# First pass in whole float32 products on both halves of TensorE, row sums shared between two passes, second and third pass in groups of two

**Profile.** One profiled execution on the slowest core, in us unless ns is written; L12 is line 12 of the kernel. 1 busy time (PEld: TensorE's weight loads), 2 busy tenths in 40 slices (PEclk: granted clock), 3 DMA queues, 4 the chain that ended last, 5 costly groups with the idle time before them and its releaser, 6 DMA issues. The chain is left out here.

```text
span 3083.4 us, 29992 instructions
## 1 busy us (share of the span) xinstructions
PE 2987.4 (97%) x11137; PEld 1613.2 (52%) x11137; DVE 1728.5 (56%) x2685; ACT 1658.0 (54%) x1181; POOL 108.6 (4%) x183
## 2 busy tenths in 40 slices
PE   8999999999999999999999999999999999987887
PEld 4666665544445555555545555555546666642223
DVE  8767788897856545444444454555457777720000
ACT  2344433210036666666646554544447888877776
POOL 1000000000000000000000000000000000000000
PEclk9999999999999999999999999999999999999999
DMA  9899898888855565555555555555567889899997
GB/s 361 343 351 348 330 333 329 318 300 300 302 203 201 211 224 202 216 209 208 208 196 204 197 209 201 208 204 208 203 231 291 338 339 349 338 386 420 421 420 323
DMA packets 124063, 862.10 MB, mean 280 GB/s; under 512 B 15437, under 2 KB 15886, under 8 KB 21518
## 3 DMA queue, kind: packets, MB, share of 16 engines
q1 hardware_dynamic: 115200, 838.91, 72.7%
q0 software_dynamic: 6912, 18.88, 1.6%
q10 hardware_dynamic: 1806, 2.39, 0.2%
HBM read 851.74 MB, written 8.39 MB: 279 GB/s over the span
## 5 line engine op out<-in xcount | busy, mean ns | idle before, releaser
L809 ACT ACTIVATE adj<-adj 128x2048 f32<-128x2048 f32 x528 | 1001.7, 1909 | 531.0 <-PE ps L585 450.6
L957 DVE TENSOR_TENSOR lo<-adj,hi 128x1536 fp32r<-128x1536 f32 (+1 forms) x562 | 915.7, 1633 | 632.9 <-ACT hi L816 591.7
L585 PE MATMUL ps<-adj,h_whole 128*128 128x512 f32 (+1 forms) x2112 | 1089.9, 606 | 0.9 <-ACT adj L809 0.6
L585 PE MATMUL ps<-hi,h 128*128 128x512 f32 (+1 forms) x3108 | 1030.7, 464 | 2.7 <-ACT hi L816 2.6
L585 PE MATMUL ps<-adj,h_one 128*64 128x512 f32 x2448 | 805.7, 610 | 59.5 <-ACT adj L809 59.5
L816 ACT ACTIVATE hi<-adj 128x1536 fp32r<-128x1536 f32 (+1 forms) x428 | 577.4, 1349 | 398.0 <-PE ps L585 330.0
L585 PEld LDWEIGHTS ps<-hi,h 128*128 128x128 f32 (+1 forms) x3108 | 597.6, 193 | 354.2 <-issue 247.1
L585 PEld LDWEIGHTS ps<-adj,h_whole 128*128 128x128 f32 (+1 forms) x2112 | 338.8, 172 | 302.6 <-issue 283.0
L585 PEld LDWEIGHTS ps<-adj,h_one 128*64 128x64 f32 x2448 | 207.0, 138 | 492.4 <-issue 335.6
L585 PE MATMUL ps<-lo,h 128*128 128x512 f32 (+1 forms) x1554 | 456.7, 397 | 2.6 <-DVE lo L957 0.8
L585 PE MATMUL ps<-adj,h_raw 128*128 128x512 f32 (+1 forms) x780 | 362.6, 596 | 14.7 <-DVE h L901 14.7
(11 more groups left out here) (97 smaller groups left out, 897.4 us busy)
## 6 DMA issues: line engine op xcount, KB each, us to landing
adj<-adj_in SPq DMA_DIRECT2D x800, 1024.0 KB, 4.9
x_s<-xb POOLq DMA_DIRECT2D x48, 128.0 KB, 3.6
xb<-x_s POOLq DMA_DIRECT2D x48, 128.0 KB, 3.6
xb<-x_in POOLq DMA_DIRECT2D x32, 128.0 KB, 5.2
u<-u_in ACTq DMA_DIRECT2D x8, 256.0 KB, 7.1
out<-xb POOLq DMA_DIRECT2D x16, 128.0 KB, 5.4
wide<-wide_in ACTq DMA_DIRECT2D x1, 96.0 KB
w<-w_in ACTq DMA_DIRECT2D x1, 64.0 KB
```

The costliest lines, as they stand in the source:

```text
L585: return nc.tensor.matmul(out, st, moving, start=start, stop=False, skip_group_check=True)
L809: nc.scalar.activation(adj[:, slot, :, :], adj[:, slot, :, :], ACT.Square).then_inc(squared, 1)
L957: nc.vector.tensor_tensor(lo[:, z % NH, 0:ph.tiles, :], adj[:, slot, 0:ph.tiles, :], hi[:, z % NH, 0:ph.tiles, :].bitcast(F32), ALU.subtra ...
```

**Starting point.**

| what | before |
| --- | --- |
| profiled execution, time / its span | 3085.31 us / 3083.4 us |
| TensorE busy | 2987.4 us (97%) |
| VectorE busy | 1728.5 us (56%) |
| ScalarE busy | 1658.0 us (54%) |
| first matmul of a turn of pass 2, 3, 4 starts at | 874.9, 1585.3, 2308.8 us |
| last matmul of a turn of pass 4 starts at | 2728.2 us |
| `lo<-adj,hi` of three pieces, VectorE, median | 1758 ns |
| `total<-total,adj`, 128x1024, VectorE, mean | 1221 and 1225 ns, 105 each |
| `adj<-adj` square, ScalarE, mean | 1909 ns |

**Task.**

```python
h = relu(layernorm(x)); x = x + adj @ (h * (u >= 0.1) / 0.9)
h = relu(layernorm(x)); deg = max(sum(adj, axis=1), 1)
x = x + relu(concat([h, (adj @ h) / deg]) @ W.T)
h = relu(layernorm(x)); x = x + (1 - 0.1*h - 0.01*sum(h * (adj @ h), axis=1))
h = relu(layernorm(x)); w = adj * adj
y = (w @ h) @ W0.T + b0; y = (w @ y) @ W1.T + b1; y = (w @ y) @ W2.T + b2
x = x + y
```

**Modification.**

- Pass 1: no block is split any more. A lone block is four float32 products of 64 columns, alternately on the two halves; a paired block is eight, each piece on the left half with this pass's factor and on the right half with the next one's. The 64-column factors are no longer parted into hi and lo for pass 1, and no column of ones is kept.
- The row sums of `adj` are made by VectorE alone, four additions of 128x512 per block (three for the first of a row). For each off-diagonal block above the second diagonal `summed_in` says whether it is summed when pass 1 or when pass 2 has it; 186 blocks are summed in pass 1, 70 in pass 2. Small matmuls (`degree_sums`) turn the sums, once per row and pass, and the degree is finished in pass 2 where pass 2 has a share.
- Passes 2 and 3: the order of the phases is by groups of two blocks: the plain products of both, then the squares (the last square of a group goes into the next group). A diagonal block, which uses the left half alone, is put together with a half block of another visit, which then uses the right half alone, and their products alternate.

```diff
@@ -49,20 +51,27 @@
 PACES = ((2, 2, 4, 2.0), (2, 2, 4, 1.0), (1, 1, 3, 1.0), (1, 1, 2, 1.0), (1, 1, 2, 0.5), (1, 1, 2, 0.34), (0, 0, 1, 0.5),
          (0, 0, 1, 0.25), (0, 0, 0, 0.0))
 LATER4 = (2, 3, 5)
-PAIRED_FIRST = 1
-LAST_SPLIT_ROW = 11
 RELEASE_US = 7.0
 LATENCY = {1: 10.0, 2: 16.0, 3: 7.0, 4: 6.0}
 PAIRED_US = {2: 5.2, 3: 5.2, 4: 2.95}
 DIAGONAL_US = {2: 3.4, 3: 5.7, 4: 3.4}
 BANKS_OF_ROW = {2: (1, 1), 3: (2, 0), 4: (1, 0)}
 
+GROUP = 2
+
+
+def summed_in(r, j):
+
+    return 2 if j >= r + 2 and (j - r) % 3 else 1
+
 
...
-    def __init__(self, s, r, j, paired, whole=False):
-        self.s, self.r, self.j, self.paired, self.whole = s, r, j, paired, whole
+    def __init__(self, s, r, j, paired):
+        self.s, self.r, self.j, self.paired = s, r, j, paired
+        self.sums = s in (1, 2) and s == summed_in(r, j)
+        self.first_sum = self.last_sum = False
         self.plain = s in (1, 2, 3)
         self.square = s >= 3 or s == 2 and paired
...
@@ -71,11 +80,14 @@
 class Phase:
 
 
-    def __init__(self, n, visit, squared):
+    def __init__(self, n, visit, squared, mate=None):
+        self.mate, self.mate_squared = mate or (None, False)
+        self.parts = [(visit, squared)] + ([mate] if mate else [])
         self.n, self.visit, self.squared = n, visit, squared
         self.halves = (visit.s, squared) in HALVES
-        self.unsplit = visit.whole or self.halves or visit.s in (2, 3) and not visit.paired
+        self.unsplit = visit.s == 1 or self.halves or visit.s in (2, 3) and not visit.paired
         self.joined = []
+        self.diagonal = self.unsplit and visit.s > 1 and not self.halves
         self.split_no = None
         self.opens = []
...
+    def _narrow(self, lones, diagonals):
+
+        for k, (v, squared) in enumerate(lones):
+            self._add(v, squared, diagonals[k] if k < len(diagonals) else None)
+        for v, squared in diagonals[len(lones):]:
+            self._add(v, squared)
 
     def _phases(self):
         self.phases = []
-        held = None
         for v in self.visits:
-            if held and v.s > 3:
-                self._add(held, True)
-                held = None
-            if v.plain:
+            if v.s == 1:
                 self._add(v, False)
-            if held:
-                self._add(held, True)
-                held = None
-            if v.square:
-                if v.s > 3:
-                    self._add(v, True)
+        for s in (2, 3):
+            visits = [v for v in self.visits if v.s == s]
+            held, diagonals = [], []
+            for k in range(0, len(visits), GROUP):
+                group = visits[k:k + GROUP]
+                plains = [(v, False) for v in group]
+                squares = held + [(v, True) for v in group[:-1] if v.square]
+                held = [(v, True) for v in group[-1:] if v.square]
+                if s == 2:
+                    for v, squared in plains:
+                        if v.paired:
+                            self._add(v, squared)
+                    self._narrow(squares, [part for part in plains if not part[0].paired])
                 else:
-                    held = v
-        if held:
-            self._add(held, True)
+                    self._narrow(plains, diagonals)
+                    diagonals = []
+                    for v, squared in squares:
+                        if v.paired or v.r == ORDER[s][0]:
+                            self._add(v, squared)
+                        else:
+                            diagonals.append((v, squared))
+            if s == 2:
+                self._narrow(held, [])
+            else:
+                self._narrow(sorted(held + diagonals, key=lambda part: not part[0].paired), [])
+        for v in self.visits:
+            if v.s > 3:
+                self._add(v, True)
+        self.sum_ends = []
+        sums = [v for ph in self.phases for v, squared in ph.parts if v.sums and not squared]
+        for v in sums:
+            row = [u for u in sums if (u.s, u.r) == (v.s, v.r)]
+            v.first_sum, v.last_sum = v is row[0], v is row[-1]
+            if v.last_sum:
+                self.sum_ends.append((v.s, v.r))
+        for n, (s, r) in enumerate(end for end in self.sum_ends if end[0] == 2):
+            self.row(s, r).sums_no = n
         self.splits = []
         for ph in self.phases:
             if not ph.unsplit:
                 ph.split_no = len(self.splits)
                 self.splits.append(ph)
-        for ph in self.phases:
-            v = ph.visit
-            if v.ends_row and (v.s != 2 or not ph.squared):
-                self.row(v.s, v.r).final = ph.n
-            if ph.squared or v.ends_row:
-                self.row(v.s, v.r).final_square = ph.n
+        for v in self.visits:
+            w = self.row(v.s, v.r)
+            w.final = max(w.final or 0, v.phases[0 if v.s == 2 else -1].n)
+            w.final_square = max(w.final_square or 0, v.phases[-1].n)
 
...
             def half_block(ph, w):
+
+
+
 
                 v = ph.visit
                 slot, slot_whole = HALVES[v.s, ph.squared]
-                plain_or_square(ph)
+                plain_or_square(ph, v, ph.squared)
+                if ph.mate:
+                    plain_or_square(ph, ph.mate, ph.mate_squared)
+                opens = not ph.mate and any((row, name) == (w, ph.bank_name) for row, name, _ in ph.opens)
                 for k in range(TB):
-                    half = k % 2
-                    st = h_one[:, v.j * SPLIT + k, slot, :, 0] if k < SPLIT else h_whole[:, v.j, slot_whole, :, 0]
+                    if ph.mate:
+                        own_product(ph.mate, plan.row(ph.mate.s, ph.mate.r).bank["pair"], k)
+                    half = 1 if ph.mate else k % 2
+                    st = h_one[:, v.j * SPLIT + k, slot, :, 0] if k < SPLIT else h_whole[:, v.j, slot_whole, :]
                     last = product(ps[half * D:(half + 1) * D, w.bank[ph.bank_name], :], st,
-                                   adj[:, v.q % NA, k, :], k < 2 and bool(ph.opens))
+                                   adj[:, v.q % NA, k, :], k < 2 and opens)
                 last.then_inc(mm, 1)
 
...
+            def own_product(v, bank, k):
+
+                if k == SPLIT:
+                    st = h_whole[:, v.j, OWN[v.s], :]
+                elif v.s == 2:
+                    st = h_raw[:, v.j * SPLIT + k, 2, 1, :]
+                else:
+                    st = h_one[:, v.j * SPLIT + k, 0, :, 0]
+                return product(ps[0:D, bank, :], st, adj[:, v.q % NA, k, :])
+
             def diagonal_block(ph, w):
+                plain_or_square(ph, ph.visit, ph.squared)
+                for k in range(TB):
+                    last = own_product(ph.visit, w.bank[ph.bank_name], k)
+                last.then_inc(mm, 1)
+
...
+            def first_block(ph, w):
 
                 v = ph.visit
-                plain_or_square(ph)
-                if ph.opens:
-                    clear(ps[:, w.bank[ph.bank_name], :])
+                opens = any((row, name) == (w, ph.bank_name) for row, name, _ in ph.opens)
+                plain_or_square(ph, v, False)
                 for k in range(TB):
-                    if k == SPLIT:
-                        st = h_whole[:, v.j, OWN[v.s], :, 0]
-                    elif v.s == 2:
-                        st = h_raw[:, v.j * SPLIT + k, 2, 1, :]
-                    else:
-                        st = h_one[:, v.j * SPLIT + k, 0, :, 0]
-                    last = product(ps[0:D, w.bank[ph.bank_name], :], st, adj[:, v.q % NA, k, :])
-                last.then_inc(mm, 1)
-
...
+            def degree_sums(r, out, at):
+                for k in range(TB):
+                    last = nc.tensor.matmul(out[:, at + k:at + k + 1], total[:, r % NT, k * P:(k + 1) * P], ones[:, 0:1],
+                                            start=True, stop=True)
+                return last
 
...
             def prepare(ph):
+                if not ph.unsplit:
+                    split(ph)
+                for v, squares in ph.parts:
+                    if v.sums and not squares:
+                        presum(v)
+
+            def split(ph):
                 v, slot = ph.visit, ph.visit.q % NA
-                if v.whole and v.paired:
-                    presum(ph)
-                if ph.unsplit:
-                    return
                 z = ph.split_no
                 if ph.hi_by_dve:
                     dve.wait_ge(squared, ph.square)
@@ -956,24 +1033,24 @@
                     dve.wait_ge(mm, plan.splits[z - NH].n + 1)
                 nc.vector.tensor_tensor(lo[:, z % NH, 0:ph.tiles, :], adj[:, slot, 0:ph.tiles, :],
                                         hi[:, z % NH, 0:ph.tiles, :].bitcast(F32), ALU.subtract).then_inc(lo_done, 1)
-                if v.s == 1 and v.paired:
-                    presum(ph)
-
-            def presum(ph):
-
-                v, slot = ph.visit, ph.visit.q % NA
```

(150 more changed lines are left out.)

105 lines of the change are left out of this document (51 added, 54 removed).

**Forecast.** TensorE was taken to bound the kernel up to the end of pass 3, with the DMA close behind in pass 1. The sum was 3085 - 90 - 55 - 35 + 15 = 2920 us, range 2865 to 2985.

**Effect.** Change in run time: -4.0%.

The changed kernel takes 2960.57 us, median of 4 runs (2958.53 to 2962.75), against 3084.86 us (3083.07 to 3085.21): a ratio of 0.9598, interval 0.9582 to 0.9615, or 124 us less. The forecast was 2920 us, in a range of 2865 to 2985. Its profiled execution took 2958.53 us, its span 2956.7 us.

A forecast was written before the change was run, and what follows sets the result against it.

The forecast's parts named there:

- Pass 1: First pass: TensorE's work falls to 665 us, loads take over for most of it; 775 us against some 865, minus 90 us.
- what is given back: Small matmuls for the degree and VectorE's 70 sums in pass 2: give back 15 us.
- no tighter than before: VectorE in pass 1: row sums cost 465 us, against some 257 us of sums and 250 us of lo before.
- Diagonal blocks, put together with half blocks: Passes 2 and 3: a diagonal block (3.4 us) absorbs a half block of 1.87 us, 31 times, minus 55 us.
- Groups of two: Passes 2 and 3: fewer changes of kind save roughly 0.15 us on each of 240 paired blocks, minus 35 us.
- Passes 4 and 5: The last two passes: claimed not to move.
- The rival: Passes 1 and 2: sums hold adj slots, delay lo and row chains, TensorE starves; near 3120 us; slower given 0.04.

**Why the prediction was right, and where its terms were off.**

The forecast was 2920 us, 165 us less than before; measured were 2960.57 us, 124 us less. The direction, the range and the order of the terms held. The sum was 41 us too hopeful: three gains were set too high, by 14, 12 and 19 us, and what is given back 4 us too high.

**The main cause.** The 136 lone blocks of the first pass take 1.72 us of TensorE instead of 2.95, because their four float32 products of 64 columns run two at a time, on the left and the right half of the array. In a pass that TensorE had filled (856 of 875 us) this frees it so far that the loads set the pace of the front, at 420 GB/s instead of 350. With these blocks put on the left half alone, everything else as changed but for some 12 us of clears, pass 1 ended at 945.8 us instead of 798.9, and the kernel took 3107.6 us, more than the 3084.8 us of the old one. With only the new first pass and its row sums, and the old order of passes 2 and 3, the kernel took 3018.7 us: 65 us of the 123 us by which the change shortens it. The Trainium skill, TensorE: Matmul & The Clock Gate, section "Part 3: Packing small matmuls — row/col tiling", says that matmuls at different tile positions of the array run concurrently. The trace agrees: two records of 0.59 us each start 0.01 us apart (at 408.85 and 408.86), and the next pair follows 0.43 us later.

**Pass 1: 90 us forecast, 76 measured. The step that failed is that VectorE's row sums would cost nothing, because VectorE would be "no tighter than before".** Its total is indeed lower (645 us against 689), and until 780 us the queue of the loads waited less for it than before: 81.9 us for sums, against 116.5 us for lo parts and sums. But before, TensorE was full and such waits cost nothing; now it is done with a lone block in 1.72 us and has no work in reserve. With the additions left out, pass 1 ended at 775.8 us, 23 us earlier; with 70 more blocks summed there it ended at 958.0 us, and the queue of the loads waited 380 us for sums. The sums cost in two ways. They hold a block's slot: between 20 and 60 us, with VectorE busy 36 of 40 us, the loads ran at 360 and 329 GB/s, and at 415 and 418 without the additions. And they stand in VectorE's order before the work on a finished row: TensorE stood still before nine turns of rows, up to 3.1 us each and 14.9 us in all, and without the additions not at all. With all sums in pass 1, TensorE's waits for VectorE's work on the rows (106 us, not counting 12.5 us at the start that all these kernels have) were twice those for loads (51 us). An addition of 128x512 took 692 ns, 2.77 us a block, where about 2.5 had been forecast. By the Trainium skill, VectorE: DVE Perf Modes, section "The TRN2 errata — SBUF-src ops pay a fixed extra latency per instruction", a float32 addition of two tensors takes (N + 151)/0.96 ns: 691 ns at 512 elements. The traces agree, with 692 ns at 512 and 1221 to 1225 ns at 1024: cutting one addition in two costs about 0.16 us.

That pass 1 without the additions ended just where the forecast had put it, at 775 us, is luck: two errors cancel. TensorE's work was set at 665 us, the blocks alone, and was 714 us without the additions and 729 with them; and the loads were set at 378 GB/s, from rate over busy share, and ran at 420, a rate that the forecast's own rows of the last pass had shown. The 90 us were also counted from "some 865" us of pass 1 before, which took 874.9; counted from there, the same end would have been 100 us.

**The granted clock fell in pass 1.** It was 1.00 in all of pass 1 before, and is 0.97 on average after, with stretches at the lower of the two levels, 1.2 GHz. The 20 us from 180 and those from 220 us read 0.83 each, and each holds a pause of TensorE of some 2.5 us before a turn; without the additions these pauses are gone and both read 1.00, though TensorE is busy for a little less time in them (16.0 and 17.4 us against 17.5 and 17.9). With all sums in pass 1 the mean is 0.91. Of the 23 us, 15.5 are longer busy time of TensorE for the same records, which goes with the lower clock, and 7.6 are more idle time. That is a sum of times and not yet a proof: where the loads set the pace, a slower TensorE may only fill idle time, so how much of the 23 us would come back with the clock alone stays open.

**Diagonal blocks, put together with half blocks: 55 us forecast, 42.5 measured.** With groups of one, the kernel took 2976.3 us with this sharing and 3018.7 without it. The price was right: shared, a diagonal block and a half block take 3.49 us, against 3.4 + 1.87. The count was wrong. The forecast took 31 blocks; the order lets only 10 in pass 2 and 14 in pass 3 find a partner. The first six diagonals of pass 2 come before any square is at hand.

**Groups of two: 35 us forecast, 16 measured.** The forecast took 0.15 us for each of 240 paired blocks. In a steady stretch a group saves 0.36 us (2 x 5.03 - 9.70), and the number of changes between split and half blocks falls from 460 to 262, which makes 36 us, as forecast. With groups of one, everything else as changed, the kernel took 2976.3 us: the grouping is worth 6.0 us in pass 2 and 13.7 in pass 3. The step that failed is carrying the saving of a steady cycle over to all of them. With VectorE's additions left out, the grouping was worth 25 us, 9.0 in pass 2 and 15.8 in pass 3, so the additions take a part of it; in pass 3 ScalarE's squares make TensorE wait 2.9 us in six places, against 0.7 us without groups. Some 11 of the 36 us are missing even without additions; where they went was not traced. That changes beside a row's turn save less is a guess.

**What is given back by the small matmuls and VectorE's 70 sums in pass 2: 15 us forecast, 11 measured** (pass 2 at 721.1 us against 710.4 in the kernel with the old order). Passes 4 and 5 did not move, as forecast.

**The rival** had the sums hold slots, delay the row chains and starve TensorE, up to 3120 us. (Its figure doesn't follow from its words: 1 us on each of 256 blocks over 2920 would be 3176.) Its mechanism is real and costs 37 us as the change stands. Its size was not reached: with all sums in pass 1 the kernel took 3092.8 us.

**What to carry to other kernels.**

A stationary operand of 64 columns leaves half of TensorE free: two such float32 products side by side take the time of one, and may beat a three-product split that also needs two other engines. When a block's time on its busiest engine is nearly halved, look next at what holds its buffer; here VectorE, 81% busy over the pass, was in the way, both by the slots that its additions held and by the row's work that stood behind them in its order, and 70 more blocks of additions used up all of the 124 us gained. An engine that is no busier than before can cost time that it did not cost before, once the engine that hid its waits is faster. When pricing a reordering, count how often the new order really meets the case (24 of the 32 diagonals of two passes found a partner), and don't carry the saving of a steady cycle over to the whole pass.

**What the runs showed of the hardware that was not expected.**

- DMA: a rate over a busy share is no ceiling. 348 GB/s at a share of 0.92 suggested 378; with TensorE out of the way the same loads reached 420 GB/s at a share of 1.01, while VectorE was busy 39 of 60 us. The last pass had run at 420 GB/s and 1.01 before the change already.
- A paired block as eight products of 64 columns, each piece streamed once to each half, takes 3.43 us (739.50 to 742.93), the same as four products of 128 columns before (739.62 to 743.06, eight records at 0.43 us).
- The mean granted clock of pass 1 was 1.00, 0.97 and 0.91 in the kernels where VectorE, with no sums, the changed share and all sums, worked 156, 645 and 842 us in it; with the lone blocks on one half, TensorE had no such holes, and it was 1.00 with 645 us of VectorE's work. The idle time in sum does not tell these apart: TensorE stood still for 62 us of pass 1 with no sums, at 1.00, and for 70 us with the changed share, at 0.97. What differs most are its pauses before the turns of the rows, nine of up to 3.1 us in the changed kernel and none with no sums.
